# A four-layer transformer on one core: phases written in a row, norm statistics in the preceding stage, bias outside the norm

## The diff under test

There are five parts.

1. The phases of an attention's middle groups are written out one after the other; the hardware loop is gone (17 turns in all: 7, 3 and 7).
2. The statistics of a norm are kept in one tile for the whole kernel. The stage ahead of a norm computes those of the tiles that are already final: six of eight at an attention's end, four in the routed experts (between the gathers), seven in the dense feed-forward. The norm computes the rest.
3. The norm's Newton step takes two operations fewer.
4. The output bias is added in the next stage instead of the norm (in L0 after the first maxima, in L1 and L2 first of all on VectorE, in the dense feed-forward before the results are added).
5. Gathers are signalled for two tiles instead of four, and the result is stored in four pieces of two tiles, each as soon as its tiles are final, within the block of the last experts.

```diff
-        def layer_norm(name, bo=None, early=None, beside=None, kv=None):
+        def token_stats(tiles):
+            for j in tiles:
+                has_stats.add(j)
+                last = nc.vector.bn_stats(stats[:, j, :], x[:, j, :])
+            return last
+
+        def layer_norm(name, bo=None, early=None, beside=None, kv=None, where=None):
...
-                        for j in range(TT):
-                            last = nc.vector.bn_stats(stats[:, j, :], x[:, j, :])
-                        link(last)
+                        link(token_stats([j for j in range(TT) if j not in has_stats]))
+                        has_stats.clear()
...
-                        link(nc.vector.tensor_tensor(w[:], w[:], ve[:], ALU.mult))
-                        link(nc.vector.tensor_scalar(w[:], w[:], -0.5, 1.5, ALU.mult, ALU.add))
-                        link(nc.vector.tensor_tensor(r0[:], r0[:], w[:], ALU.mult))
+                        link(nc.vector.scalar_tensor_tensor(out=w[:], in0=w[:], scalar=-0.5, in1=ve[:],
+                                                            op0=ALU.mult, op1=ALU.mult))
+                        link(nc.vector.scalar_tensor_tensor(out=r0[:], in0=w[:], scalar=1.5, in1=r0[:],
+                                                            op0=ALU.add, op1=ALU.mult))
...
-                        if bo is not None:
-                            dve.wait_ge(ln_bo_loaded, 16 * norms["bo"])
-                            dve.wait_ge(ln_xn_ready, (n + 1) * TT)
-                            link(nc.vector.tensor_tensor(x[:], x[:], bo_all[:].unsqueeze(1).to_broadcast([P, TT, D]),
-                                                         ALU.add))
...
+            def add_bo(dve):
+                dve.wait_ge(ln_bo_loaded, 16 * norms["bo"])
+                nc.vector.tensor_tensor(x[:], x[:], bo_all[:].unsqueeze(1).to_broadcast([P, TT, D]),
+                                        ALU.add).then_inc(ln_bo_added, 1)
+                dve.wait_ge(ln_bo_added, norms["bo"])
...
                 def phases(run, eng):
                     run(("first", None, 0), 0)
-                    if G > 1:
-                        with eng.Fori(0, G - 1) as i:
-                            run(("mid", i, 1), 1)
-                            run(("mid", i, 2), 0)
+                    for i in range(G - 1):
+                        run(("mid", i, 1), 1)
+                        run(("mid", i, 2), 0)
                     run(("last", None, 2 * G - 1), 1)
...
                 @block.vector
                 def _(dve):
+                    if add_bo and not att.parted:
+                        add_bo(dve)
...
                         maxes(("first", None, 0), 1, 1, 0)
+                    if add_bo and att.parted:
+                        add_bo(dve)
                     phases(paired_phase if att.packed else phase, dve)
                     reciprocals(("last", None, 2 * G), 1, 2 * G * steps)
+                    dve.wait_ge(fill_taken, tail_fills)
+                    token_stats(range(TTB))
                     take(("O0",), tail_fills + 2, 1)
                     normalise(4 * G, tail_fills + 1)
+                    dve.wait_ge(fill_taken, tail_fills + 2)
+                    token_stats(range(TTB, TTB + 2))
                     take(("O1",), tail_fills + 3, 1)
...
+                        if h == 0 and add_bo:
+                            add_bo(dve)
                         for q in range(4):
                             n = h * 4 + q
                             dve.wait_ge(down_ready, n + 1)
                             nc.vector.tensor_tensor(x[:, n, :], x[:, n, :], bank[4 + q][:, 0:D],
                                                     ALU.add).then_inc(down_taken, 1)
+                            if last_of_layer and n < TT - 1:
+                                dve.wait_ge(down_taken, n + 1)
+                                token_stats([n])
...
+                    for q in range(4) if shared_expert else ():
+                        sp.wait_ge(added, (choices - 1) * TT + 2 * q + 2)
+                        sp.dma_start(out.rearrange("(j p) d -> p j d", p=P)[:, 2 * q:2 * q + 2, :],
+                                     x[:, 2 * q:2 * q + 2, :]).then_inc(x_stored, 16)
...
-                                                         ).then_inc(gathered[c][j // 4], 16)
+                                                         ).then_inc(gathered[c][j // 2], 16)
...
                         for j in range(TT):
-                            if j % 4 == 0:
-                                dve.wait_ge(gathered[c][j // 4], gathered_before[c] + 16 * TT // 2)
+                            if j == 4 and c == choices - 1 and not shared_expert:
+                                dve.wait_ge(added, n_added + 4)
+                                token_stats(range(4))
+                            if j % 2 == 0:
+                                dve.wait_ge(gathered[c][j // 2], gathered_before[c] + 16 * TT // 4)
...
-        with nc.Block() as block:
-            @block.sync
-            def _(sp):
-                sp.dma_start(out.rearrange("(j p) d -> p j d", p=P), x[:]).then_inc(x_stored, 16)
-                sp.wait_ge(x_stored, 16)
```

More of the change, by code:

```diff
@@ L180, in build @@
         token_no = sb("token_no", [P, TT])
+        stats = sb("norm_stats", [P, TT, 6])
         below = sb("below", [P, P])
@@ L243, in build @@
         norms = {"calls": 0, "chain": 0, "bo": 0}
+        has_stats = set()
         ln_chain = sem("ln_chain")
         ln_bo_loaded = sem("ln_bo_loaded")
+        ln_bo_added = sem("ln_bo_added")
         ln_var_ready = sem("ln_var_ready")
@@ L250, in build @@
         ln_transposed = sem("ln_transposed")
-        def layer_norm(name, bo=None, early=None, beside=None, kv=None):
+        def token_stats(tiles):
[4 more added lines that the diff above has]
+        def layer_norm(name, bo=None, early=None, beside=None, kv=None, where=None):
             n = norms["calls"]
             norms["calls"] += 1
+            bo_all = sb(name + "_bo", [P, D], F32, where) if bo is not None else None
             with ExitStack() as own:
-                stats = sb(name + "_stats", [P, TT, 6], F32, own)
                 mv = sb(name + "_mv", [P, TT, 2], F32, own)
@@ L266, in layer_norm @@
                 w = sb(name + "_w", [P, TT], F32, own)
-                bo_all = sb(name + "_bo", [P, D], F32, own)
                 with nc.Block() as block:
@@ L341, in _ @@
                                 last.then_inc(ln_tr_ready, 1)
+            def add_bo(dve):
[3 more added lines that the diff above has]
+                dve.wait_ge(ln_bo_added, norms["bo"])
+            return add_bo if bo is not None else None
         class SplitWeights:
@@ L465, in first_of_all @@
                         early(sp)
-                layer_norm(norm, bo=bo, early=first_of_all)
+                add_bo = layer_norm(norm, bo=bo, early=first_of_all, where=own)
                 if att.packed:
@@ L1532, in feed_forward @@
         def feed_forward(name, tiles, hid, gated, func, up, down, bias=False, beside=None, making=None,
-                         routing=None):
+                         routing=None, add_bo=None, last_of_layer=True):
             mats = 2 if gated else 1
@@ L1692, in _ @@
                                                     ALU.add).then_inc(down_taken, 1)
+                            if last_of_layer and n < TT - 1:
+                                dve.wait_ge(down_taken, n + 1)
+                                token_stats([n])
         scattered = sem("ex_scattered")
-        gathered = [[sem(f"ex_gathered{c}_{half}") for half in range(2)] for c in range(2)]
+        gathered = [[sem(f"ex_gathered{c}_{pair}") for pair in range(4)] for c in range(2)]
         moved = {"scattered": 0, "gathered": [0, 0]}
@@ L1734, in routed_experts @@
                 for c in range(choices):
-                    moved["gathered"][c] += 16 * TT // 2
+                    moved["gathered"][c] += 16 * TT // 4
                 sorted_loaded = [shared(f"ex_sorted_loaded{i}") for i in range(parts)]
@@ L1835, in _ @@
                     over_experts(sp, tile_starts(sp), None, store, next_weights)
+                    for q in range(4) if shared_expert else ():
+                        sp.wait_ge(added, (choices - 1) * TT + 2 * q + 2)
+                        sp.dma_start(out.rearrange("(j p) d -> p j d", p=P)[:, 2 * q:2 * q + 2, :],
+                                     x[:, 2 * q:2 * q + 2, :]).then_inc(x_stored, 16)
+                    if shared_expert:
+                        sp.wait_ge(x_stored, 64)
                     if kv:
@@ L2236, in build @@
             (up, down), magnitudes, mean, making = ternary_weights(raw, tern_loaded, l1)
-            layer_norm("n3", bo="L1f_b2", beside=(magnitudes, mean))
+            add_b2 = layer_norm("n3", bo="L1f_b2", beside=(magnitudes, mean), where=l1)
```

(10 more changed lines are left out.)

## What the kernel has to compute

```python
x = x + L0_xattn(layernorm(x), ctx, ctx, ...)          # n0: 16 heads of 64, 1,024 keys, biases
x = x + L0_ffn(layernorm(x), ...)                      # n1: top-2 of 8 experts, gated
x = x + L1_xattn(layernorm(x), ctx, ctx, mask, ...)    # n2: one head of 256
x = x + L1_ffn(layernorm(x), ...)                      # n3: ternary weights, gelu, bias b2
x = x + L2_xattn(layernorm(x), ctx, ctx, mask, ...)    # n4: 16 heads of 16
x = x + L2_ffn(layernorm(x), ...)                      # n5: one of 8 experts
x = x + L3_xattn(layernorm(x), ctx, ...)               # n6: 16 heads of 64, no biases
x = x + L3_ffn(layernorm(x), ...)                      # n7: shared expert and top-2 of 8 experts
```

## The kernel as it stood

| what | us |
|---|---|
| median of 3 executions | 2308.32 (2303.89 to 2312.76) |
| the profiled execution | 2305.06 |
| its span | 2303.3 |
| TensorE busy with matmuls | 2046.6 (89%) |
| VectorE busy | 1246.1 (54%) |
| ScalarE busy | 967.2 (42%) |
| GpSimd busy | 322.7 (14%) |
| TensorE idle for normalised tiles (7 of the 8 norms) | 50.6 in all, longest 12.5 |
| in n3: statistics begin / ScalarE's passes over the raw weights and its table load end | 880.73 / 886.04 |
| L0 attention: one turn of the loop (two phases) | 65.25 |

### Its profile

How to read it: one execution, slowest core, us unless ns; L and a number is a source line. 1 busy time by engine, 2 the same in 40 slices (tenths; PEclk the granted TensorE clock), 3 DMA queues, 4 the chain that set the end, 5 groups by cost and what they waited for, 6 DMA issues and landing times. The chain is left out here.

```text
span 2303.3 us, 40592 instructions
## 1 busy us (share of the span) xinstructions
PE 2046.6 (89%) x14282; PEld 1558.9 (68%) x14282; DVE 1246.1 (54%) x2341; ACT 967.2 (42%) x1770; POOL 322.7 (14%) x360
## 2 busy tenths in 40 slices
PE   4999999999899696689999967858999999889994
PEld 3777777776689465466666646646677766779994
DVE  5555555555233465677777753155667765631111
ACT  3455545554232223366666632345666565211110
POOL 1111111111200200001100101122222221020002
PEclk8999999999899898799999987969999999899997
DMA  2400000003712700100000025431111110242311
GB/s 72 137 11 10 10 10 5 8 8 114 248 70 99 292 30 3 50 9 1 11 2 8 3 68 168 140 110 47 52 41 50 49 42 15 101 171 76 118 69 61
DMA packets 92718, 149.17 MB, mean 65 GB/s; under 512 B 11562, under 2 KB 68786, under 8 KB 88370
## 3 DMA queue, kind: packets, MB, share of 16 engines
q1 hardware_dynamic: 64984, 116.59, 15.0%
q10 hardware_dynamic: 23808, 20.98, 2.7%
q0 software_dynamic: 3840, 10.49, 1.5%
HBM read 103.33 MB, written 44.70 MB: 64 GB/s over the span
## 5 line engine op out<-in xcount | busy, mean ns | idle before, releaser
L763 PE MATMUL psum<-ident,L_prob 128*128 128x128 f32 x3136 | 425.0, 279 | 39.3 <-ACT L_probT L980 31.7
L763 PEld LDWEIGHTS psum<-ident,L_prob 128*128 128x128 f32 x3136 | 352.3, 142 | 151.4 <-ACT L_prob L914 72.9
L1040 DVE TENSOR_REDUCE L_negmax<-psum 128x1 f32<-128x1024 f32 x256 | 301.5, 1219 | 259.1 <-PE psum L718 259.1
L914 ACT ACTIVATE L_prob<-psum,L_negmax 128x1024 f32<-128x1024 f32 x256 | 283.7, 1112 | 283.9 <-DVE L_negmax L1040 283.7
L733 PE MATMUL psum<-L_probT,L_V 128*64 128x256 f32 (+2 forms) x3200 | 349.1, 389 | 5.7 <-ACT L_probT L980 5.7
L718 PE MATMUL psum<-L_K,L_Q 64*128 64x512 f32 (+1 forms) x2048 | 295.5, 417 | 15.2 <-ACT L_prob L914 7.8
L1188 DVE COPY L_probT<-psum 128x512 f32<-128x512 f32 x392 | 252.3, 684 | 75.7 <-PE psum L763 69.6
L733 PEld LDWEIGHTS psum<-L_probT,L_V 128*64 128x64 f32 (+2 forms) x3200 | 188.3, 131 | 137.4 <-issue 68.2
L980 ACT COPY L_probT<-psum 128x512 f32<-128x512 f32 x392 | 210.5, 585 | 137.0 <-PE psum L763 135.1
L718 PEld LDWEIGHTS psum<-L_K,L_Q 64*128 64x128 f32 (+1 forms) x2048 | 181.7, 188 | 78.4 <-issue 34.9
L914 ACT ACTIVATE L_prob<-L_prob,L_negmax 128x1024 f32<-128x1024 f32 x128 | 147.6, 1153 | 151.3 <-DVE L_negmax L1060 151.3
(11 more groups left out here) (350 smaller groups left out, 2707.5 us busy)
## 6 DMA issues: line engine op xcount, KB each, us to landing
L3f_up_sb<-in_L3f_up SPq DMA_DIRECT2D x8, 1888.0 KB
k_ahead<-ahead_stage ACTq DMA_DIRECT2D x32, 256.0 KB, 3.4
L0f_up_sb<-in_L0f_up SPq DMA_DIRECT2D x8, 1024.0 KB
v_ahead<-values_stage ACTq DMA_DIRECT2D x32, 256.0 KB, 2.7
L_k_raw<-k_ahead SPq DMA_DIRECT2D x16, 512.0 KB, 3.5
L_V<-v_ahead SPq DMA_DIRECT2D x16, 512.0 KB, 3.3
L_mraw<-in_L_mask SPq DMA_DIRECT2D x2, 2048.0 KB, 16.3
ctxT<-in_L3f_down SPq DMA_DIRECT2D x4, 944.0 KB
```

What stands on the lines that cost most here:

```text
L763: last = nc.tensor.transpose(TR[i][:, j * P:(j + 1) * P], prob[:, s % att.probs, kt * P:(kt + 1) * P], ident[:])
L914: nc.scalar.activation(prob[:, s % att.probs, :], src, ACT.Exp, bias=negmax[:, s:s + 1], accum_out=sums[:, s:s + 1]).then_inc(prob_ready, 1)
L1040: nc.vector.tensor_reduce(negmax[:, s:s + 1], SPAN[s % 2], AX_X, ALU.max, negate=True).then_inc(max_ready, 1)
```

## Measured

Faster: a run takes 0.8% less time than it did.

| | before | after |
|---|---|---|
| median of 8 executions, us | 2308.53 (2303.89 to 2312.84) | 2291.46 (2283.22 to 2297.74) |
| ratio | | 0.992 (95%: 0.9903 to 0.9936) |
| the profiled execution / its span, us | 2305.06 / 2303.3 | 2295.09 / 2293.3 |

The kernel is 17.1 us faster.

The account below looks back on a forecast made before the run. TensorE was taken to bound the kernel. Savings of 9 (statistics), 3 (operations), 1 (bias), 2 (gathers), 2 (store) and 1 (loop) sum to 18 us off 2308.32: 2290 us, range 2275 to 2303.

Parts of the forecast that it names:

- The loop: In the attention's middle groups: writing out 17 turns saves at most 2.6 us of turn-round; 1 us counted.
- The early statistics: Ahead of the norms: statistics moved into VectorE's idle time save 11.2 us in sum, 9 counted since part is hidden.
- Two operations fewer per norm: In each of eight norms: two small operations fewer at 0.2 us each, 3 us in all.
- The bias: Output bias moved from four norms: about 0.8 us each off the path, taken back at L1; 1 us counted.
- Gathers in pairs and the store in pieces: Shorter last adds save 0.8 us at three places, 2 us; storing a quarter last at the end saves perhaps 2.
- The way to be slower: In each of 34 phases TensorE waits about 1.5 us for instructions: 51 us, near 2341 us; slower by over 0.5%: 0.08.

## Review

### Why the prediction was right in the sum and wrong in its parts

The forecast was 2290 us and 2291.46 were measured. The sum came out by luck: the loop brought 8 us where 1 was forecast, and the norms 6.8 where 13 were. (The norms are called n0 to n7 in their order, the layers L0 to L3.)

The main cause of the measured outcome is the written-out loop. Alone, on the kernel before, it took 2299.13 us against 2308.08, a ratio of 0.9965 (0.995 to 0.9981): 8 of the 17 us. The rest came from the end of the program (3.9 us between TensorE's last matmul and the end of the span), from the norms (net 6.8 us, by the sum of the eight stretches from the last addition to the first matmul behind the transposes) and from gathers in pairs ahead of two norms (1.3 us). These are 20 us, more than the 17 measured; in the profiled executions the matmuls of L1's attention took 2.2 us of it back (90.0 us before, 92.2 after), at a granted clock of 0.94 instead of 0.97.

- **The loop: 1 us forecast, at most 2.6; 8 measured.** The step that failed was to take TensorE's idle time in a phase (0.05 to 0.12 us) as all that a loop can cost. A turn of the attention's loop (two phases) fell from 65.25 to 64.72 us in L0, from 51.86 to 51.53 in L3, and from about 95.1 to 94.4 in L2 where its clock was full: 7 x 0.53 + 7 x 0.33 + 3 x 0.65 = 8.0 us. Most of this time was counted as busy: in L0's turn five groups of matmuls stood behind two or three waits in a row, against values worked out from the loop's counter, and started 0.07 to 0.17 us late, while the modelled ends of the matmuls before them covered the gap or most of it. Another 0.1 us a turn, before two key projections with a single wait, has no cause shown. "Perfetto Trace Analysis" of the Trainium skill, section "Tensor Engine Instruction (MATMUL, LD_WEIGHTS)", says that a matmul's end is an estimate from its size; the trace agrees, with 65.25 - 64.72 = 0.53 us gone from a turn that showed 0.17 us of idle time.
- **The early statistics: 9 us forecast; 5.9 by the traces, and the total can't tell.** That they fit into idle time of VectorE held. That the gain passes on at nearly every norm didn't: with the statistics back in the norms, the first matmul came later by 2.5, 1.3 and 2.1 us at n4, n6 and n7, and by less than 0.3 at the others. At n1 ScalarE is busy with copies of projections and takes the square root no earlier; at n3 it is busy with the weights' magnitudes (this was foreseen); at n2 the block's end waits for the queue that issues L1's loads, at 795.2 us before and after; at n5 TensorE has projections to do. In total time the kernel with the statistics back in the norms was only 0.9 us slower (2292.31), inside the spread.
- **Two operations fewer per norm: 3 us forecast.** This was misread from the diff, and the list of the five parts says it too: three operations go and two come, so it is one fewer, 0.2 us a norm (from the reciprocal's start to the first tile 1.05 us before, 0.84 after), 1.6 us at most. No run had this part alone.
- **The bias: 1 us forecast; about zero in these stretches.** It saved 0.5 to 1.1 us at n0, n3 and n4 (what is left of their gain without the early statistics and the shorter Newton step) and lost more at L1 than was foreseen, where the stretch from the last addition before n2 to the first projection grew by 2.9 us. With L1's bias alone put back into the norm that stretch fell from 20.19 to 17.65 us. The kernel then took 2283.19 us, but the cause of that is open: in its trace slower matmuls take the 2.5 us back within L1, and 4.4 of the 5.9 us between the two profiled executions lie ahead of n1, where both kernels run the same instructions.
- **Gathers in pairs and the store in pieces: 2.8 us forecast for the program's end (0.8 of additions, 2 of the store); 3.9 measured.** The last additions fell from 1.67 to 0.88 us and the end behind them from 5.1 to 2.5. The mechanism held, since the trace before shows gathers, additions and store there with nothing beside them; the store was sized 0.6 too small, and 0.5 us came ahead of the last additions. At the two other expert stages 1.6 us were forecast for pairs; from TensorE's last matmul to the last addition it is 0.3 us less ahead of n2 and 1.0 ahead of n6. No run had this part alone.
- **The way to be slower, a wait for instructions at 1.5 us in each phase, did not come.** No number of the trace before stood behind that price. The larger of the two instruction queues moved 1.70 MB instead of 0.82, but the written-out turns of L0 took 64.71 to 64.73 us, all alike.

So 1 us was forecast where 8 came, and 13 (statistics, operations, bias) where the norms brought 6.8: errors of +7 and -6 us cancelled, which is no merit of the argument.

### What to carry to other kernels

The hardware loop's price lay here less in its turn-round than in waits on values that depend on the counter, and most of it didn't show as idle time; so compare the starts of the same instructions with and without the loop. Work taken out of a stage's chain is a gain only where that chain ends the stage: ask for each stage which wait ends last (here a square root, a queue of loads, or other matmuls hid four of the seven gains). Work moved to the head of the next block is on the path if the first instruction behind it is waited for, however small that one is. And a faster time alone doesn't show what an edit is worth: look first whether the two traces already part ahead of the edit's place.

### What the runs showed of the hardware that was not expected

- Two or three waits in a row, on values worked out from the loop's counter, delayed TensorE by 0.07 to 0.17 us while the profile had it 99.6% busy (32.58 of 32.70 us); the loop's branch of 0.21 us on its sequencer caused no delay in the turn looked at.
- The granted clock at the same place varied with no plain link to the pause ahead of it. In the first 16 us of L1's attention it was 0.90 after a pause of 7.19 us (before), 0.71 after 11.51 us (after), and 0.57 after 8.60 us (with L1's bias in the norm).
- The same instructions ran at different speeds in different executions: sixteen matmuls near the start of L0, equal in two kernels, took 3.78 us in one and 2.05 in the other. In the changed kernel's eight executions the time went with the mean granted clock: 0.948 and 0.949 in the two shortest (2283.22 and 2284.90 us), 0.943 in the two longest (2296.86 and 2297.74); in the seventeen of the kernel before the link is weaker (0.949 in the shortest, 0.945 in the longest). So part of the spread of 14 us between executions goes along with TensorE's clock; what decides the clock of an execution is not shown.
